# Softmax of a windowed attention stack: exponential per group of keys, taken on ACT straight from the scores

### What does this kernel compute?

```python
def attn_layer(x, Wqkv, qs, ksc, Wo):
    q, k, v = heads(x @ Wqkv)                 # 16 heads of 64
    q = l2norm(q) * qs; k = l2norm(k) * ksc
    q = q * cos * scale + rotate_half(q) * sin * scale
    k = k * cos / scale + rotate_half(k) * sin / scale
    # windows of 32 queries, each sees its own and the preceding window: 64 keys
    sim = jnp.einsum('bhwie,bhwje->bhwij', bq, bk2) * QK_SCALE
    sim = jnp.where(mask, -jnp.finfo(sim.dtype).max, sim)
    attn = jax.nn.softmax(sim, -1)
    out = jnp.einsum('bhwij,bhwje->bhwie', attn, bv2)
    return out @ Wo
for i in range(6):
    x = attn_layer(shift_tokens(x), ...) + x
    x = ffn_layer(shift_tokens(x), ...) + x
```

### Which lines change?

DVE still takes the maximum of each group of 64 keys, now negated. The subtraction on DVE is gone. ACT takes the exponential from the scores in PSUM with the negated maximum as its bias; a bias is one number for each partition, so that a split takes eight instructions of 128x64 where it took one of 128x512. Each also accumulates the sum of its group into `den`, and the sum on DVE is gone. The maximum, the reciprocal and the multiplication stay on DVE. The order of the steps is unchanged.

```diff
@@ scalar
                 elif step == "exp":
-                    act.wait_ge(*p_shifted(i, n + 1))
-                    nc.scalar.activation(pr[:, n, :], pr[:, n, :], ACT.Exp).then_inc(p_exp.sem, 1)
+                    act.wait_ge(*top_made(i, n + 1))
+                    for g in range(8):
+                        own = slice(2 * W * g, 2 * W * (g + 1))
+                        last = nc.scalar.activation(pr[:, n, own], s_ps[n % 2][:, own], ACT.Exp, bias=top[:, n, g:g + 1], accum_out=den[:, n, g:g + 1])
+                    last.then_inc(p_exp.sem, 1)
@@ vector
                 elif step == "shift":
                     dve.wait_ge(*s_made(i, n + 1))
                     dve.wait_ge(*pT_made(i - 1, n + 1))
-                    red(top[:, n, :], keys(s_ps[n % 2][:]), op=ALU.max, axis=X_AXIS).then_inc(top_made.sem, 1)
-                    dve.wait_ge(*top_made(i, n + 1))
-                    tt(keys(pr[:, n, :]), keys(s_ps[n % 2][:]), bc(top[:, n, :], 2, 2 * W), ALU.subtract).then_inc(p_shifted.sem, 1)
+                    red(top[:, n, :], keys(s_ps[n % 2][:]), op=ALU.max, axis=X_AXIS, negate=True).then_inc(top_made.sem, 1)
                 elif step == "sum":
                     dve.wait_ge(*p_exp(i, n + 1))
-                    red(den[:, n, :], keys(pr[:, n, :]), op=ALU.add, axis=X_AXIS).then_inc(sum_step.sem, 1)
-                    dve.wait_ge(*sum_step(i, 2 * n + 1))
                     nc.vector.reciprocal(inv[:, n, :], den[:, n, :]).then_inc(sum_step.sem, 1)
-                    dve.wait_ge(*sum_step(i, 2 * n + 2))
+                    dve.wait_ge(*sum_step(i, n + 1))
                     tt(keys(pr[:, n, :]), keys(pr[:, n, :]), bc(inv[:, n, :], 2, 2 * W), ALU.mult).then_inc(p_scaled.sem, 1)
```

More of the change, by code:

```diff
@@ L628, in layer_stack @@
         (proj_made, sq_made, ss_made, rn_made, qn_made, t1_made, t2_made, added, pool_added, flip_made, qkT_kept,
-         v_made, v_kept, v_moved0, v_moved1, s_made, p_shifted, p_exp, p_scaled, pT_made, pT_kept,
+         v_made, v_kept, v_moved0, v_moved1, s_made, p_exp, p_scaled, pT_made, pT_kept,
          o_made, oT_kept, y_made, x_added, xf_made, var_made, rstd_made, xn_made, xnT_made, xnT_kept,
@@ L633, in layer_stack @@
             t2_made=CHUNKS, added=CHUNKS - len(POOL_ADDS), pool_added=len(POOL_ADDS), flip_made=CHUNKS, qkT_kept=CHUNKS,
-            v_made=4, v_kept=4, v_moved0=16 * 2, v_moved1=16 * 2, s_made=SPLITS, p_shifted=SPLITS, p_exp=SPLITS,
+            v_made=4, v_kept=4, v_moved0=16 * 2, v_moved1=16 * 2, s_made=SPLITS, p_exp=SPLITS,
             p_scaled=SPLITS, pT_made=SPLITS, pT_kept=SPLITS, o_made=PARTS, oT_kept=PARTS, y_made=1, x_added=2,
             xf_made=1, var_made=1, rstd_made=1, xn_made=HALVES, xnT_made=1, xnT_kept=1, up_made=NF, gelu_made=NF,
-            hh_made=NF, fy_made=1, x_done=2, ss_step=CHUNKS, top_made=SPLITS, sum_step=2 * SPLITS, f_step=2 * HALVES)
+            hh_made=NF, fy_made=1, x_done=2, ss_step=CHUNKS, top_made=SPLITS, sum_step=SPLITS, f_step=2 * HALVES)
         (in_made, in_kept, out_ready, out_made, out_read), sig3 = m.signals(
```

### What does the profiler show before the change?

How to read it: one execution, slowest core, us unless ns; L and a number is a source line. 1 busy time by engine, 2 the same in 40 slices (tenths; PEclk the granted TensorE clock), 3 DMA queues, 4 the chain that set the end, 5 groups by cost and what they waited for, 6 DMA issues and landing times. The chain is left out here.

```text
span 883.2 us, 14772 instructions; the slowest of 8 cores (873.8 to 883.2 us)
## 1 busy us (share of the span) xinstructions
PE 660.5 (75%) x4920; PEld 445.0 (50%) x4920; DVE 701.2 (79%) x1453; ACT 488.2 (55%) x1082; POOL 489.0 (55%) x520
## 2 busy tenths in 40 slices
PE   2000168998989999899899989998636888696995
PEld 1000025666666666666566657666523444464553
DVE  4989788899999998998998899998658766653444
ACT  0010036686868686868686777777425555363210
POOL 3525696958595958686777868684034405320000
PEclk9555569999999999999999999999967799898787
DMA  6600001010331042105100500001004000000000
GB/s 174 165 0 0 0 0 44 1 43 1 93 75 42 2 104 62 44 1 154 29 27 22 144 23 22 27 17 43 1 16 143 2 1 1 1 2 2 0 1 13
DMA packets 35227, 34.04 MB, mean 39 GB/s; under 512 B 7376, under 2 KB 27600, under 8 KB 35152
## 3 DMA queue, kind: packets, MB, share of 16 engines
q1 hardware_dynamic: 34288, 32.49, 14.0%
q10 hardware_dynamic: 864, 0.61, 0.2%
HBM read 21.82 MB, written 0.26 MB: 25 GB/s over the span
## 5 line engine op out<-in xcount | busy, mean ns | idle before, releaser
L749 POOL TENSOR_TENSOR stack_rn<-stack_ss,all_neg_half 128x8 f32<-128x8 f32 x96 | 170.1, 1779 | 92.4 <-DVE stack_ss L984 91.1
L755 POOL TENSOR_TENSOR stack_t<-stack_qn,stack_sinq 128x256 f32<-128x256 f32 x192 | 157.8, 842 | 22.9 <-DVE stack_qn L989 22.9
L864 PE MATMUL stack_q_ps<-early_wqk,stack_XT 128*128 128x512 f32 x192 | 100.6, 628 | 5.6 <-issue 4.1
L804 ACT COPY early_QT<-stack_tr_ps 64x256 f32<-64x256 f32 x192 | 70.1, 365 | 40.2 <-PE stack_tr_ps L876 38.2
L996 DVE TENSOR_TENSOR stack_t<-stack_qn,stack_cosq 128x512 f32<-128x512 f32 x96 | 83.3, 868 | 0.8
L789 ACT ACTIVATE stack_sq<-stack_q_ps 128x512 f32<-128x512 f32 x96 | 56.9, 600 | 46.0 <-PE stack_q_ps L864 45.4
L982 DVE TENSOR_REDUCE stack_ss<-stack_sq 128x8 f32<-128x512 f32 x96 | 65.1, 678 | 19.7 <-ACT stack_sq L789 19.6
L989 DVE TENSOR_TENSOR stack_qn<-stack_q_ps,stack_rn 128x512 f32<-128x512 f32 x96 | 65.7, 685 | 11.5 <-POOL stack_rn L749 10.0
L876 PE MATMUL stack_tr_ps<-all_first_ident,stack_t 128*128 128x128 f32 x384 | 60.0, 280 | 15.8 <-DVE stack_t L1000 12.7
L876 PEld LDWEIGHTS stack_tr_ps<-all_first_ident,stack_t 128*128 128x128 f32 x384 | 46.5, 144 | 44.5 <-DVE stack_t L1000 30.4
L853 PE MATMUL stack_y_ps<-all_first_ident,all_X 128*128 128x128 f32 x4 | 1.3, 440 | 89.8 <-SPq L723 88.9
(11 more groups left out here) (320 smaller groups left out, 1615.6 us busy)
## 6 DMA issues: line engine op xcount, KB each, us to landing
stack_V<-stack_V SPq DMA_DIRECT2D x24, 384.0 KB, 3.4
early_wqk<-in_wqkv SPq DMA_DIRECT2D x12, 512.0 KB, 6.1
early_wv<-in_wqkv SPq DMA_DIRECT2D x6, 512.0 KB, 9.7
early_wo<-in_wo SPq DMA_DIRECT2D x6, 512.0 KB, 11.3
early_w<-in_w SPq DMA_DIRECT2D x6, 341.0 KB, 10.5
stack_V<-stack_V SPq DMA_DIRECT2D x24, 64.0 KB, 3.1
early_w<-in_w SPq DMA_DIRECT2D x6, 192.0 KB, 8.0
late_moe_w_g<-in_moe_w_g SPq DMA_DIRECT2D x1, 1024.0 KB, 10.2
```

The costliest lines, as they stand in the source:

```text
L749: pool.tensor_tensor(rn[:, n, :], ss[:, n, :], neg_half[:, 0:8], ALU.pow).then_inc(rn_made.sem, 1)
L755: last = pool.tensor_tensor(o, x, s, ALU.mult)
L804: copy(QT[rows, 2 * g:2 * g + 2, 4 * t:4 * t + 4, h, :], tr_ps[rows, 0:2, :].rearrange("p c (w x) -> p c w x", x=W))
L864: mm(bank(step, n)[:], hT(n % 2), wqk[:, p, n // 2].rearrange("p c n -> p (c n)"), start=True, stop=True) \
```

### What were the times without the change?

| what | value |
|---|---|
| time, median of 3 runs | 880.95 us (880.76 to 881.56) |
| span of the profiled execution, slowest core | 883.2 us |
| spans of the 8 cores | 873.8 to 883.2 us |
| PE busy | 660.5 us, 75% |
| DVE busy | 701.2 us, 79% |
| ACT busy | 488.2 us, 55% |
| POOL busy | 489.0 us, 55% |

### What was predicted before the run?

The prediction took ACT to become the limit, with 42 to 45 us of work in a turn of 41.8: a turn of about 44.5 us, 2.7 longer, times twelve is 32 us, a little hidden, so 911 us, between 872 and 945.

### Did it help?

The edit cost 5.7% of the run time.

| what | before | after |
|---|---|---|
| time, median | 880.95 us | 931.8 us |
| ratio, 95% interval | | 1.0571 (1.0554 to 1.0588) |
| span of the profiled execution, slowest core | 883.2 us | 929.8 us |
| DVE busy | 701.2 us | 644.4 us |
| ACT busy | 488.2 us | 572.3 us |

The kernel became 50.8 us slower. DVE lost 57 us of busy time and ACT gained 84 us. One of the four executions after the change took 975.3 us, with the cores of one die at a lower granted clock; the ratio leaves it out.

A forecast was written before the change was run, and what follows sets the result against it.

The forecast's parts named there:

- DVE and PE share the limit before: In the stack from 160 to 390 us: DVE busy 92%, PE 91%, ACT 74%; a turn lasts 41.8 us.
- the relief of DVE: Subtraction and sum leave DVE: 1.37 us a split, 5.5 us a turn; DVE falls to 33 us, PE stays near 38.
- 128x64 pieces with a bias take 320 ns each and a split's eight pairs 3.3 to 4.1 us: On ACT: eight pieces give 2.6 us; accumulator reads hide the overlap and add 0.1 to 0.2 us each.
- ACT becomes the limit: In a turn ACT gains 11 to 14 us, reaching 42 to 45 where a turn lasts 41.8; turn about 44.5 us.
- the forecast's rule: ACT's whole work in a turn, 42 to 45 us, is set against the turn of 41.8 us.
- the copies which free PSUM wait behind the eight: ACT issues in order, so its copies that free PSUM for PE wait behind the eight exponentials; no separate size.
- the softmax chain of a split grows and costs: Softmax chain of each split: grows by about 1.6 us instead of shrinking.
- The strongest way to the other side: Accumulator free, neighbours overlap: ACT 36.5 us, DVE 33, PE sets a turn of 40.6; 866 us; chance of faster 0.20.

### Why was the prediction right in direction and short in size?

**The cause, as the runs show it.** The change costs 50.8 us since ACT issues in order and had only some 2.4 us to spare in the part of a turn that holds the four exponentials. Eight 128x64 exponentials with sums hold ACT for 2.33 us a split where one of 128x512 held it for about half a microsecond: 7 us more a turn in a part of 19.2 us in which ACT was already busy for 16.0. After the change that part takes 23.6 us, with ACT busy for 23.0. With DVE's relief kept and ACT's single exponential put back the kernel took 0.984 of the time before: beside that kernel, each microsecond of added ACT time behind the first 2.4 made a turn one longer. With unrelated work of about ACT's added length put behind each single exponential it took 1.04 (five pairs) to 1.07 (six pairs), on either side of the change's 1.057. With 5.3 us of such work a turn where ACT was waiting for PE anyway it took 0.985: one microsecond in all.

**That DVE and PE share the limit before, and the relief of DVE is worth little.** Right. It took 5.5 us a turn off DVE's path by the sum of its rows; in one turn of each trace DVE was busy for 38.0 us before and 33.3 after, where 33 was forecast. Alone it gave back only 1.6%, 14 us, since PE was as full as DVE.

**That 128x64 pieces with a bias take 320 ns each and a split's eight pairs 3.3 to 4.1 us.** Here the prediction failed in size. The row's duration was nearly right (337 ns), but it is not the price. An exponential and its read together start 0.29 us after the pair before; without the read a piece follows after 0.198 us. The read had been put at 0.1 to 0.2 us on top of a piece that no longer overlaps, a guess with no row behind it; it added 0.09 us, and the pieces still overlapped. The split held ACT for 2.33 us, and its net gain was about 1.8 us, not 2.7 to 3.5. The Trainium skill, "ScalarE: Activation LUTs", section "What ACT_TABLE_LOAD costs", states about 280 ns plus 0.833 ns an element for an ACTIVATE with a pointer bias, and an overlap of about 93 ns. By that page an estimate for 64 elements is 333 ns and a start every 240 ns; the trace without the sums shows 346 ns and 198 ns for pieces read from PSUM, and there the measurement decides.

**That ACT becomes the limit because its work in a turn, 42 to 45 us, exceeds the turn of 41.8.** This is the step that failed. ACT's work came to 38.1 us in a turn of 45.5 to 46.1, and ACT was idle for 16% of it. By the forecast's rule the new work would first have filled all of the 10.8 us a turn in which ACT was idle. It could use only about 2.4 of them, because it arrived where ACT had no more room and the other idle time stood elsewhere. So the time grew by 4.2 us for each of the twelve turns, more than the 2.7 that was forecast. By the average the change should have been free; by the part it could not be. The two errors had opposite signs: the added work was overestimated by half to nearly double (11 to 14 us a turn, measured 7), and the room for it was overestimated too; the first made the forecast too slow, the second too fast. That the forecast of 911 us came as near to the measured 931.8 us as it did is in part luck.

**That the copies which free PSUM wait behind the eight.** Right: the copy of Q^T starts only after the last piece, PE waits 15 us in the stack for ACT's copy of K^T, a wait that was not there before, and all of PE's waits for ACT grew from 10 to 70 us. DVE's wait for ACT's squares (14 us before, 63 after) says less: it was 54 us too with the single exponential put back, in a kernel that is faster.

**That the softmax chain of a split grows and costs.** It shows no cost of its own. With unrelated work behind a single exponential the chain stays short; with ACT held for 2.16 us a split the ratio was then 1.0405 (1.042 was worked out ahead from ACT's time alone), and with 2.49 us it was 1.0731. The change, with its long chain and 2.33 us, has 1.0571, where a straight line between the two gives 1.057.

**The strongest way to the other side: the accumulator free, neighbours overlapping, ACT at 36.5 us a turn, 866 us.** With the sums left out the pieces did overlap, even more than assumed, and the kernel still took 1.010 of the time before, 43.1 us a turn and not 40.6. PE's part in that sum was right: with ACT's single exponential put back a turn was 1.2 us shorter than before, as forecast, and 0.984 of 881 us is the 866 us. What it left out was again the place of ACT's work. Even free sums would not have made the change pay. The eight reads of a split cost 8 x 0.09 us; leaving them out gave back 41 us (1.0571 to 1.0100), most of the loss.

### What carries over to other kernels?

Before moving work to an engine with idle time, cut one period of the pipeline at the place where the work will stand, and read that engine's busy time there, not over the whole stage: ACT was 74% busy on average, 83% around its exponentials, and 67% in the other part, and such work cost one for one in the first, after its first 2.4 us, and next to nothing in the second. A fused operation on another engine that has to be cut into pieces, one for each bias or each accumulator, should be priced by the distance between the starts of the pieces. Where the accumulated sum brings an instruction of its own for each piece, one reduction of 0.68 us on an engine with room can be cheaper than eight reads on one without; no run here put the sum back on DVE with the rest of the change kept, so that stays open.

### What did the runs show of the hardware?

An accumulated sum on ACT appears as a separate ACTIVATION_READ_ACCUMULATOR, one for each of the 384 pieces. The exponentials and the reads on either side of one another overlap: a pair starts every 0.29 us with the source in PSUM and every 0.333 us with the source in SBUF, while the two rows read 0.34 and 0.19 to 0.23 us. Sums of row durations overstate such pairs by about 60% (SBUF) to 95% (PSUM).

The granted clock of PE goes with the length of a turn. In the changed kernel a turn at 1.00 took 46.08 us and one with a mean of 0.96 took 47.09; with six pairs of unrelated work behind each single exponential the two were 46.55 and 47.57 us. No run held the clock.

DVE's last multiplication became slower though nothing was changed in it, 1089 ns on average after 888 ns before. Its two sources are in SBUF. On the profiled core it took 0.69 us in 25 of 48 cases before and in 17 of 48 after; every slower one falls together with an addition or a multiplication on POOL that also reads SBUF. The two timelines of the changed kernel, DVE and then POOL:

```profile
423.03 1.74 DVE L1012 TENSOR_TENSOR stack_pr<-stack_pr,stack_inv 128x512 f32<-128x512 f32 x1
...
425.96 0.69 DVE L1012 TENSOR_TENSOR stack_pr<-stack_pr,stack_inv 128x512 f32<-128x512 f32 x1
```

```profile
422.97 1.27 POOL L760 TENSOR_TENSOR stack_t<-stack_t 128x512 f32<-128x512 f32 x1 [0.63 <-DVE stack_t L999]
```

The one beside the addition ends 1.74 us after its start and 0.5 us after the addition's end at 424.24; the one alone takes 0.69 us. The Trainium skill, "SBUF — State Buffer", section "SBUF: two separate sides", says that a DVE operation with two SBUF inputs and a GpSimd operation that reads SBUF exclude each other on a shared port pair for the whole instruction. This trace agrees, with these numbers; no run took the addition away. It is a small part of the result: 0.2 us for each of 48 splits, and the kernel with the lighter DVE and ACT's single exponential has the same slow multiplication (1100 ns) and is faster than before.
